# Twenty matrix products into free PSUM banks between the gather and the first expert tile

## The chip, the cores and the metric

The kernel runs on one core of a Trainium2 chip. The metric is the time of one execution on the device in microseconds (us); shorter is better. Three runs of the kernel before took 581.69, 582.30 and 581.66 us. The times below that have a place ("at 154.16") are microseconds from the start of the profiled span.

## The reference

An input x of 8 x 512 rows of 256 numbers goes through two layers, each with a residual and a layer norm:

```
ah = tanh(a); y = scan over time of (y * ah + b * x)
x = layernorm(x + y @ w_out.T + b_out)

logits = x @ router_w.T; probs = softmax(logits)          # 8 experts
top_w, top_i = top_k(probs, 2); top_w = top_w / sum(top_w)
h = gelu(x @ w1[e]); y = h @ w2[e]                         # 256 -> 1024 -> 256
x = layernorm(x + sum over the two experts of top_w * y)
```

The 4096 rows (N) each go to two of the eight experts (E).

## The kernel before, in words

The first stage goes over the input in 16 chunks of 256 rows. TensorE transposes a chunk, VectorE scans it, TensorE projects it, VectorE normalises it, and the normalised rows are stored to HBM twice: as they are, and as a high and a low f16 half (`xh_rows`). TensorE also forms the router logits. These products are f32.

The routing stage works out, on VectorE, the two best experts of each row. `both` (a tile of 128 partitions and 256 columns of f16 zeros and ones) says which experts each row goes to. TensorE multiplies it by a triangle of ones (`from16`, line 576, into bank 5) and by ones (`ones16`, line 577, into bank 4) to count places; VectorE reads bank 4 at line 871 and bank 5 at line 888. Then 64 small products (line 583) sort the rows by expert into tiles of 256, and line 587 transposes the rows' weights, which VectorE copies to `wabT` (line 969, semaphore `wabT_ready`); SP stores them to HBM. The table of which expert each tile has (`expert`) and the number of tiles in use (`used`) are read into registers of each engine that needs them (line 322, called from `tiles_used`, for `used`; lines 591 and 609 for `expert`). `tables_ready` says that both tables stand.

The expert stage has up to 39 tiles (`NJ`); 36 are used here. For each tile j:

- GpSimd gathers the tile's rows from `xh_rows` with two indirect DMAs of 128 rows (`gather`, line 468, each adding 16 to `xg_loaded[j % 2]`), and the rows' weights (`gather_w`, line 480).
- SP transposes the gathered rows with two DMA transposes (`transpose_g`, line 383), which wait until `xg_loaded` is 32 for the first tile; `xgT_ready` says when they are done.
- TensorE's `up` does 48 products of 128x256 f16 against 128 columns (lines 602, 603 and 604: high by high, high by low, low by high), into banks 0 to 3.
- ScalarE's gelu (line 728) and VectorE's split into two f16 halves (lines 980 and 982) follow, four quarters a tile.
- TensorE's `down` does 48 products (lines 620, 621, 622) into banks 6 and 7; ScalarE copies and weights the result (line 737), and GpSimd adds the rows to HBM by indirect DMA (`scatter`, line 491).

The order on each engine is written out by `skewed`: at step s TensorE does `up` of tile s - 1 and then `down` of tile s - 2. GpSimd does, at step s, the gather of tile s, the scatter of tile s - 3 and the weights' gather of tile s - 1, in that order on one queue. ScalarE and VectorE split the weights of the next experts (lines 718 and 941) between the first tiles. In the last stage the rows are read again and normalised.

The change stands in TensorE's program between the wait for `tables_ready` (line 625) and the call of `skewed` for the expert stage (line 626). These are the lines around it:

```
            pe.wait_ge(tables_ready, 1)
            skewed(pe, NJ, [(1, up), (2, down)], last=LAST, there=tiles_used(pe))
```

In `up` of the first tile the waits that stand ahead of the first product are these:

```
                e = pe.value_load(expert[0:1, bass.ds(j, 1)], min_val=0, max_val=E - 1)
                pe.wait_ge(w_ready, e * 2 + 2)
                pe.wait_ge(xgT_ready[u], 32 * (half + 1))
```

Of the kernel before, what the change touches and what calls it, by code (L numbers as in the profile page):

```python
# [41 lines left out]
def skewed(eng, n, stages, first=0, last=0, there=None, unroll=2):  # L42

    looped = [s for s in stages if s[0] is not None]
    deepest = max(lag for lag, _ in looped)
    lo = max(deepest + 2, first)  # L50
    lo += -lo % unroll
    hi = n - last
    hi -= (hi - lo) % unroll

    def straight(steps):
        for s in steps:
            for lag, stage in stages:
                if lag is None:
                    if s < first:
                        stage(s)  # L60
                elif n - last <= s - lag < n:
                    with eng.If(there > s - lag):
                        stage(s - lag, (s - lag) % unroll, (s - lag) // unroll)
                elif 0 <= s - lag < n - last:
                    stage(s - lag, (s - lag) % unroll, (s - lag) // unroll)

    straight(range(lo))
    if hi > lo:
        with eng.Fori(lo // unroll, hi // unroll) as i:
            for v in range(unroll):  # L70
                for lag, stage in looped:
                    stage(i * unroll + (v - lag), (v - lag) % unroll, i + (v - lag) // unroll)
    straight(range(hi, n + deepest))


def build(nc, x, a, b, w_out, b_out, router_w, w1, w2, out, xh_rows, xs_rows, w_rows):
    B, S, D = x.shape
    E, _, H = w1.shape
    N = B * S
    NT = N // P  # L80
# [25 lines left out]
    with ExitStack() as ctx:  # L106
        def sb(name, shape, dt):
            return ctx.enter_context(nc.sbuf_tensor(name, shape, dt))

        def sem(name):  # L110
            return ctx.enter_context(nc.semaphore(name))

        def pair(name, n=2):
            return [sem(f"{name}{u}") for u in range(n)]

        bank = [ctx.enter_context(nc.psum_tensor(f"bank{i}", [P, 512], F32)) for i in range(8)]
# [15 lines left out]
        ones16 = sb("ones16", [P, P], F16)  # L132
# [160 lines left out]
        wabT_ready = sem("wabT_ready")  # L293
        w_stored = sem("w_stored")
        dump_ready = sem("dump_ready")
        xg_loaded = pair("xg_loaded")
# [24 lines left out]
        def tiles_used(eng):  # L321
            return eng.value_load(used[0:1, 0:1], min_val=1, max_val=NJ)
# [195 lines left out]
        def _(pe):  # L518
# [56 lines left out]
            both_v = both[:, :, :].rearrange("p e t -> p (e t)")  # L575
# [4 lines left out]
            for h in range(2):  # L580
                pe.wait_ge(onehot_ready, h + 1)
                for n in range(NH):
                    last = pe.matmul(bank[n % K][:, 0:NQ], row1h[h][:, :, n], col1h[h][:, :, n],
                                     start=(h == 0 and n < K), stop=(h == 1 and n >= NH - K))
# [38 lines left out]
                last.then_inc(down_done, 1)  # L623

            pe.wait_ge(tables_ready, 1)
            skewed(pe, NJ, [(1, up), (2, down)], last=LAST, there=tiles_used(pe))


# [411 lines left out]
```

## Time and profile before

| | us |
|---|---|
| median of 3 runs | 581.69 |
| the runs | 581.69, 582.30, 581.66 |
| the profiled execution | 581.67 |
| its span, from its first instruction to its last | 579.9 |
| TensorE busy in the span | 466.6 (80%) |
| VectorE, ScalarE, GpSimd busy | 338.1, 247.8, 341.1 |
| mean granted clock of TensorE | 0.899 |

The profile is that of one execution. PE is TensorE's products, PEld its weight loads, which overlap the products; a "q" behind an engine's name is its sequencer. The granted clock is TensorE's, as a share of full speed: 1.00 is 2.4 GHz, 0.50 is 1.2 GHz, and a value between is a mean over a stretch that holds both. A product's duration in the timeline holds the time that its last results need to come out, so the pace of a run of products is read from one start to the next. Idle time of an engine stands in brackets with what ended it.

### The profile page before, as it was taken

To read this page: it belongs to the slowest core of one execution; us is meant where nothing else is said; L and a number is where in the kernel's file an instruction comes from. 1 tells how busy PE (TensorE), PEld (TensorE's weight loads), DVE (VectorE), ACT (ScalarE), POOL (GpSimd) and SP (SyncE) were. 2 spreads that over 40 slices of the span, in tenths; PEclk is the share of its full clock that TensorE was granted. 3 is DMA by queue.
4 is the path that set the end of the run, shared out by engine and by line. 5 is a ranking of instruction groups with operands and counts; after the bars stand their busy time and mean duration, and the time that the engine had idled before them with its cause. 6 is when DMAs were issued, how large, how long until landed. Compare 5 with 4: busy or idle time off the path is not lost.

```text
span 579.9 us, 12792 instructions
## 1 busy us (share of the span) xinstructions
PE 466.6 (80%) x3913; PEld 409.8 (71%) x3914; DVE 338.1 (58%) x617; ACT 247.8 (43%) x387; POOL 341.1 (59%) x279
## 2 busy tenths in 40 slices
PE   3887787051399989999999999999999999999200
PEld 2676567041288878888888888888888888888100
DVE  2899996898189985534535445354353453543082
ACT  2365466945086763324334243332332433423154
POOL 6244545115718888776766767677677676764332
PEclk9988977555599999999999999999999999999655
DMA  4876959900322354534534446344354454541578
GB/s 135 300 234 206 316 171 373 350 1 2 91 55 38 59 88 69 91 67 73 81 72 74 71 74 89 66 76 76 72 81 73 73 81 72 78 70 20 93 229 297
DMA packets 88794, 67.28 MB, mean 116 GB/s; under 512 B 45688, under 2 KB 84416, under 8 KB 88768
## 3 DMA queue, kind: packets, MB, share of 16 engines
q1 hardware_dynamic: 62544, 38.84, 24.0%
q0 software_dynamic: 16128, 18.93, 21.8%
q10 hardware_dynamic: 10096, 9.19, 4.7%
q8 instruction: 14, 0.23, 0.2%
q14 instruction: 12, 0.10, 0.1%
HBM read 35.17 MB, written 22.32 MB: 99 GB/s over the span
## 4 chain that ended last, share of the span: by engine, by line
PE 58%; DVE 20%; DMA 6%; POOL 5%; issue 5%; ACT 2%; ACTq 1%; SPq 1%; DVEq 0%; POOLq 0%
PE bank L602 10%; PE bank L603 9%; PE bank L604 9%; PE bank L620 9%; PE bank L621 9%; PE bank L622 9%; DVE wbuf L812 5%; DVE arena L773 3%; POOL arena L468 3%; DVE stats L789 2%; POOL xs_rows L491 2%; DMA arena<-arena 2%; DVE fstats L993 2%; DMA arena<-xh_rows,idx 1%; DMA xs_rows<-arena,idx 1%
## 5 line engine op out<-in xcount | busy, mean ns | idle before, releaser
L602 PE MATMUL bank<-arena,wbuf 128*128 128x256 f16 x576 | 158.3, 275 | 24.5 <-DMA arena<-arena 23.4
L980 DVE TENSOR_SCALAR arena<-arena,hs 128x512 f16<-128x512 f32 x144 | 70.6, 490 | 173.2 <-ACT arena L728 170.1
L491 POOL DMA_INDIRECT xs_rows<-arena,idx x72 | 120.2, 1669 | 80.8 <-ACT arena L737 62.5
L603 PE MATMUL bank<-arena,wbuf 128*128 128x256 f16 x576 | 158.2, 275 | 0.0
L604 PE MATMUL bank<-arena,wbuf 128*128 128x256 f16 x576 | 158.2, 275 | 0.0
L620 PE MATMUL bank<-wbuf,arena 128*128 x576 | 157.0, 273 | 1.0 <-ACT arena L737 1.0
L621 PE MATMUL bank<-wbuf,arena 128*128 x576 | 157.0, 273 | 0.0
L622 PE MATMUL bank<-wbuf,arena 128*128 x576 | 157.0, 273 | 0.0
L728 ACT ACTIVATE arena<-bank,unz 128x512 f32<-128x512 f32 x144 | 98.8, 688 | 94.9 <-PE bank L604 94.1
L982 DVE SCALAR_TENSOR_TENSOR arena<-arena,hs 128x512 f16<-128x512 f32 x144 | 108.3, 752 | 5.1
L468 POOL DMA_INDIRECT arena<-xh_rows,idx x72 | 80.5, 1119 | 35.1 <-issue 33.3
L480 POOL DMA_INDIRECT wsl<-w_rows,idx x72 | 81.5, 1132 | 21.9 <-issue 21.6
L737 ACT ACTIVATE arena<-bank,wsl 128x256 f32<-128x256 f32 x72 | 30.2, 471 | 149.6 <-PE bank L622 149.6
L602 PEld LDWEIGHTS bank<-arena,wbuf 128*128 x576 | 56.8, 99 | 32.9 <-issue 25.9
L620 PEld LDWEIGHTS bank<-wbuf,arena 128*128 128x128 f16 x576 | 56.3, 98 | 7.9 <-issue 1.3
L604 PEld LDWEIGHTS bank<-arena,wbuf 128*128 x576 | 56.8, 99 | 6.9
L603 PEld LDWEIGHTS bank<-arena,wbuf 128*128 x576 | 56.8, 99 | 6.9
L621 PEld LDWEIGHTS bank<-wbuf,arena 128*128 128x128 f16 x576 | 56.3, 98 | 6.6
L622 PEld LDWEIGHTS bank<-wbuf,arena 128*128 128x128 f16 x576 | 56.4, 98 | 6.5
L450 POOL TENSOR_TENSOR wbuf<-wbuf 128x512 f16<-128x512 f32 x16 | 18.9, 1180 | 45.0 <-ACT wbuf L665 45.0
L536 PE MATMUL bank<-wbuf,arena 128*128 128x256 f32 x128 | 39.6, 463 | 6.1 <-DVE arena L773 6.0
L941 DVE SCALAR_TENSOR_TENSOR wbuf<-wbuf,ws 128x2048 f16<-128x2048 f32 x16 | 36.8, 2341 | 1.4 <-ACT wbuf L718 1.2
(144 smaller groups left out, 426.0 us busy)
## 6 DMA issues: line engine op xcount, KB each, us to landing
wbuf<-L_ffn_w SPq DMA_DIRECT2D x16, 1024.0 KB, 6.1
xs_rows<-wbuf ACTq DMA_DIRECT2D x17, 256.0 KB, 5.7
wbuf<-L_attn_x SPq DMA_DIRECT2D x16, 256.0 KB, 3.7
xh_rows<-wbuf ACTq DMA_DIRECT2D x16, 256.0 KB, 6.4
wbuf<-xs_rows SPq DMA_DIRECT2D x8, 512.0 KB, 4.6
out<-wbuf SPq DMA_DIRECT2D x8, 512.0 KB, 3.2
arena<-xh_rows,idx POOLq DMA_INDIRECT x72, 2.8
arena<-arena SPq DMA_TRANSPOSE x72, 3.3
```

The lines of the kernel that those rows point to most:

```text
L468: nc.gpsimd.indirect_dma_start(out=xg[u][:, q, :], out_offset=None, in_=xh_rows, in_offset=bass.IndirectOffsetOnAxis(ap=idx[:, 0, j * SUB ...
L480: nc.gpsimd.indirect_dma_start(out=wsl[u][:, q:q + 1], out_offset=None, in_=w_rows, in_offset=bass.IndirectOffsetOnAxis(ap=idx[:, 1, j * S ...
L491: nc.gpsimd.indirect_dma_start(out=xs_rows, out_offset=bass.IndirectOffsetOnAxis(ap=idx[:, 2, j * SUB + q:j * SUB + q + 1], axis=0), in_=y ...
L602: pe.matmul(o, w_hi, x_hi, start=(dc == 0), stop=False)
L603: pe.matmul(o, w_hi, x_lo, start=False, stop=False)
L604: last = pe.matmul(o, w_lo, x_hi, start=False, stop=(dc == DC - 1))
L620: pe.matmul(o, hh[u][:, hc, c], w_hi, start=(hc == 0), stop=False)
L621: pe.matmul(o, hh[u][:, hc, c], w_lo, start=False, stop=False)
L622: last = pe.matmul(o, hl[u][:, hc, c], w_hi, start=False, stop=(hc == HC - 1))
L728: act.activation(g[:, q, :], bank[q][:, :], ACT.Gelu, scale=unz[:, 0:1]).then_inc(gelu_done, 1)
L980: dve.tensor_scalar(hi, g[:, q, :], hs[:, 0:1], None, ALU.mult).then_inc(hh_done, 1)
L982: dve.scalar_tensor_tensor(out=lo, in0=g[:, q, :], scalar=hs[:, 0:1], in1=hi, op0=ALU.mult, op1=ALU.subtract).then_inc(h_ready, 1)
```

## The change

Behind the wait for `tables_ready`, TensorE waits for `wabT_ready` and for the landing of the first tile's two gathered blocks of rows (`xg_loaded[0]` at 32). Then it does 20 products of `ones16` and `both` of 256 columns, by turns into bank 4 and bank 5. Nothing reads their results. The loads of the tables into TensorE's registers and `up` of the first tile come behind them.

```
--- before.py
+++ after.py
@@ -623,6 +623,10 @@
                 last.then_inc(down_done, 1)
 
             pe.wait_ge(tables_ready, 1)
+            pe.wait_ge(wabT_ready, 1)
+            pe.wait_ge(xg_loaded[0], 32)
+            for n in range(20):
+                pe.matmul(bank[4 + n % 2][:, 0:E * NT], ones16[:, :], both_v, start=True, stop=True)
             skewed(pe, NJ, [(1, up), (2, down)], last=LAST, there=tiles_used(pe))
```

`both_v` is `both` as 128 partitions by E * NT = 256 columns; `ones16` is 128 x 128 f16 ones.

## Rows read from the trace of the kernel before

**Rows 1.** The page: granted clock in 40 slices of 14.5 us; shares of the chain.
```profile
PEclk9988977555599999999999999999999999999655
...
PE 58%; DVE 20%; DMA 6%; POOL 5%; issue 5%; ACT 2%; ACTq 1%; SPq 1%; DVEq 0%; POOLq 0%
```

**Rows 2.** Chain of waits from 146 to 175 us: start us, us, what.
```profile
147.02 2.78 DMA arena<-xh_rows,idx
...
149.91 1.31 SPq L383
151.26 2.65 DMA arena<-arena
153.91 0.25 issue
...
162.17 0.56 issue
162.73 2.00 ACT wbuf L718
...
174.85 3.04 POOL xs_rows L491
```

**Rows 3.** Timeline of TensorE, tile 0 and the start of tile 1.
```profile
154.16 0.39 PE L602 MATMUL bank<-arena,wbuf 128*128 128x256 f16 x1 [21.01 <-DMA arena<-arena]
154.34 0.42 PE L603 MATMUL bank<-arena,wbuf 128*128 128x256 f16 x1
...
159.04 0.42 PE L604 MATMUL bank<-arena,wbuf 128*128 128x256 f16 x1
159.25 0.35 PE L602 MATMUL bank<-arena,wbuf 128*128 128x256 f16 x1
...
159.54 0.27 PE L604 MATMUL bank<-arena,wbuf 128*128 128x256 f16 x1
...
161.84 0.27 PE L604 MATMUL bank<-arena,wbuf 128*128 128x256 f16 x1
...
163.04 0.28 PE L602 MATMUL bank<-arena,wbuf 128*128 128x256 f16 x1 [0.93 <-issue]
```

**Rows 4.** Windows: length, TensorE busy (products), granted clock, DMA share, GB/s.
```profile
154.16:159.39 5.23, 5.23 (x25) 0.50 0.46 95
159.39:162.11 2.72, 2.72 (x25) 1.00 0.18 48
...
36.51:39.92 3.41, 3.41 (x8) 0.50 0.87 299
...
46.75:50.16 3.41, 2.81 (x7) 0.50 0.82 258
...
122.95:132.63 9.68, 9.45 (x64) 0.50 0.01 2
```

**Rows 5.** Who waited for whom on TensorE, 165 to 260 us: total, times, longest.
```profile
PE bank L602 <- DMA arena<-arena: 2.4, 2, 1.7
```

**Rows 6.** Timeline of GpSimd at the first scatter.
```profile
174.85 3.04 POOL L491 DMA_INDIRECT xs_rows<-arena,idx  x1 [13.33 <-ACT arena L737]
```

**Rows 7.** Windows of TensorE in the expert loop: the first of six alike.
```profile
230.00:280.00 50.00, 50.00 (x461) 1.00 0.49 79
```

**Rows 8.** Timeline of VectorE: last read of bank 5, and the copy to wabT.
```profile
114.45 0.42 DVE L888 TENSOR_TENSOR slot<-bank,incl 128x256 f32<-128x256 f32 x1
...
136.23 0.27 DVE L969 COPY wabT<-bank 64x128 f32<-64x128 f32 x1
```

**Rows 9.** Timeline of TensorE: the routing product of the same operands.
```profile
111.08 0.42 PE L577 MATMUL bank<-both,ones 128*128 128x256 f16 x1
```

**Rows 10.** Register loads of TensorE: duration ns min/median/max, first and last start.
```profile
L322 PEldq TENSOR_LOAD <-used x1: 492/492/492, 136.3 to 136.3; - x1
...
L591 PEldq TENSOR_LOAD <-expert x2: 312/315/318, 137.2 to 160.0; - x2
...
L591 PEldq SEQ_ASSERT  x2: 18/18/18, 137.8 to 160.6; - x2
```

## The prediction

> **What bounds the kernel now.** I read the page first. Its clock line is near full speed in the first slices, at 5 (half of full, that is 1.2 GHz of the two levels) through the routing stage, and at 9 from the first expert tile on; its chain of waits gives TensorE 58% of the span [rows 1]. So the expert loop is bound by TensorE, and what a microsecond is worth at its start must be read there. The chain of waits around that start [rows 2] goes: the second gather of tile 0 is issued at 147.02 and has landed 2.78 us later, at 149.80; SP issues the two transposes at 149.91; the last transpose ends at 151.26 + 2.65 = 153.91; 0.25 us later the first product of `up` of tile 0 starts. Before it TensorE had stood idle for 21.0 us [rows 3]. Then `up` of tile 0 is itself on the chain until 162.17, and ScalarE and VectorE go on from its last activation.
>
> The timeline of TensorE in that tile [rows 3] shows two paces for one shape: from the 2nd to the 24th product, 154.34 to 159.04, 22 steps of 0.214 us; from the 27th to the 48th, 159.54 to 161.84, 21 steps of 0.1095 us. The windows say why [rows 4]: granted clock 0.50 from 154.16 to 159.39, 1.00 after. The clock came back 5.23 us after TensorE's first product of the tile. From the first product to the 25th (159.25) the tile took 5.09 us for 24 steps; at the full pace it is 24 x 0.1095 = 2.63. With the 0.07 us lost in the next two steps (0.29 for 0.22, to 159.54), the low clock costs this tile **2.53 us**. That is all that this change can get.
>
> **Where those 2.53 us would go.** `up` of tile 1 starts at 163.04, after a pause of 0.93 us that follows the last activation of tile 0 [rows 3]; its operands were transposed right behind tile 0's. Everything the chain names next, ScalarE's weight split at 162.73, VectorE's, and GpSimd's first scatter at 174.85 [rows 2], hangs on tile 0's end. After that TensorE waits only 2.4 us in two places, on transposed rows, and these end a run of GpSimd work [rows 5]. GpSimd began that run only when ScalarE released the first scatter, after 13.33 us of idling [rows 6]. So both sides move together and the waits do not swallow the gain. From 230 us on TensorE is busy without a gap at clock 1.00; the first 50 us stretch stands for six alike, up to 530 [rows 7]. I count every microsecond saved in tile 0 once, at the end.
>
> **The parts of the change.**
> The wait for `wabT_ready` costs nothing: the copy that signals it ends at 136.50 [rows 8], 13 us before the gather lands.
> The banks are free: VectorE's last read of bank 5 starts at 114.45 [rows 8], bank 4 is read before that, and no later product writes either; so no one waits for the fill.
> The wait for the gathered rows releases TensorE at 149.80. From a landing to a first product TensorE took 0.25 us [rows 2]; I put the first fill product at 150.05. What is queued behind this wait on TensorE is two register loads and tile 0's `up`, and `up` could not start before 154.16 anyway.
> The 20 products have the shape of `up`'s: 128x256 f16 against 128 columns [rows 3, 9]. At the low pace they take 20 x 0.214 = 4.27 us, to 154.32: **0.16 us too late** for tile 0. At the full pace they take 2.2 us. If the clock rises inside them, they end before 154.16 and cost nothing.
> The register loads (which tile count, which expert) were done at 136.3 to 137.8, far ahead [rows 10]; now they come behind the fill. I cost them at nothing: the second expert load was done by 160.6 while tile 0's products still started up to 161.84 [rows 3, 10], so they run beside products queued ahead. Without that cover they cost about 1.5 us (137.8 less 136.3).
> The transposes keep their place; TensorE reading SBUF beside DMA transposes already happens in every tile. No queue of SP or POOL gets an instruction more.
>
> **When the clock rises** is the term that the trace does not show for this place. Three rows bound it. Late: 5.23 us after the first product, as in tile 0 [rows 4], which puts it at 155.28. Early: in the first stage the clock was low from 36.51 to 39.92 and from 46.75 to 50.16, 3.41 us each, with TensorE mostly busy [rows 4]; so 153.46. Gain late: 0.97 us of `up` at half pace lose 0.47, and 0.16 is late: 2.53 - 0.63 = **1.90**. Gain early: **2.53**, as the fill is then done at 153.9. No row excludes a rise later than 155.28; that is a rival. I take the middle, 4.32 us, a rise at 154.37: 0.16 late and 0.03 lost, a gain of **2.35 us**. I lean to the middle because the rows are of the same engine at the same level, and nothing says which is nearer.
>
> **The sum.** The profiled execution took 581.67 us, 579.9 of it span; the median of the runs shown is 581.69, so one stands for the other. 581.67 - 2.35 = **579.3 us**.
>
> **Rivals.**
> A, *the rise comes later than 155.28* (18%). Low stretches of 3.41 and 5.23 us stand in one trace [rows 4], 1.82 apart; if the place is loose by as much again, the rise comes up to 157.1. Its middle, 156.2, leaves 1.88 us of `up` at half pace: 0.92 lost, 0.16 late, a gain of 1.45 and 580.2 us; at 157.1 the gain is 1.0 and the time 580.7. A rise after 156.8 leaves less than 1.16. Against it: the fill is followed by `up` without a gap, one unbroken run of products. "TensorE: Matmul & The Clock Gate" of the Trainium skill, part 1, "What's actually happening", speaks for A: the transition point moves with where the first matmul falls, and one kernel had 6, 11 or 14 slow products. By that rule eight products more or fewer would be slow, an estimate of 0.8 us between executions; the shown times of this kernel lie within 0.64 us, which neither proves nor excludes it.
> B, *no rise by such products* (8%). For it: the 64 small products of the routing stage, 9.45 us busy of 9.68, left the clock at 0.50 [rows 4]. Against it: they are 78 columns wide, the fill has `up`'s 256, and `up` did bring it back. Then tile 0 rises as now, only 0.16 later: 581.8 us, no change.
> C, *the gain is lost before the gapless part* (4%): GpSimd's run, and not tile 0, sets when the rows of the later tiles come. Then the waits of 2.4 us, the longest of 1.7 [rows 5], grow by 2.35, and the time is 581.7. Against it: the 13.33 us of idling ahead of that run [rows 6].
> D, *the register loads fall bare and the clock sinks back* (3%, slower). Place: between the fill and `up`. If TensorE's sequencer cannot run ahead of twenty slow products, the loads start at 154.32, end 1.5 us later, and with 0.25 of start `up` begins at 156.07, 1.9 late. With the clock low all through tile 0 as now that is 581.67 + 1.9 = 583.6 us; with a clock that has risen it is still a gain of 0.6. So it decides only if both happen. The same page of the Trainium skill, in its table at the top, gives TensorE a queue of 64; 20 products and their 20 weight loads fit. The overlap at 160 us agrees.
>
> **How the numbers follow.** The forecast's own range is 1.90 to 2.53 of gain: 579.1 to 579.8, with 67%. The runs differ by up to 0.64 us, and GpSimd's run could come out about that much shorter or longer, so the low end is 581.67 - 2.53 - 0.5 = 578.6. The high end takes in A to its edge: 580.8. B, C and D lie outside (15%). 0.2%, or 1.16 us, is about what a measurement here can tell from no change. Faster by that: the forecast (67%) and A up to 156.8 (15%): 0.82. Same: the rest of A (3%), B and C: 0.15. Slower: D, 0.03.
>
> **What would show it.** Right: 20 products between about 150.0 and 154.3 with the clock at 1.00 by 155.3; `up` of tile 0 from about 154.3 to 159.8 instead of 162.1, nearly all steps at 0.11; the first scatter near 172.5; TensorE gapless at 230 as before. Wrong: a rise still near 159.4 (B), one after 155.3 (A), a gap before `up` with register loads in it (D), or a first scatter that moves while TensorE's waits on transposed rows grow (C).

## The result, and the profile after

The kernel with the 20 products took 579.08 us in the median of 12 runs (577.11 to 581.00), the kernel before 581.78 us in the median of 12 (579.93 to 582.48). The ratio is 0.9957, 95% interval 0.9943 to 0.9970: 2.5 us less, 1.7 to 3.3. Measured twice more, beside the kernels below, the ratio was 0.9970 (0.9953 to 0.9986) and 0.9974 (0.9957 to 0.9992): 1.7 and 1.5 us. The mean of the three is 1.9 us.

The profiled execution took 579.39 us, 577.7 of it span. The page's clock line and shares of the chain (against [rows 1]):

```profile
PEclk9986977555699999999999999999999999999755
...
PE 60%; DVE 18%; DMA 6%; POOL 5%; issue 5%; ACT 2%; ACTq 1%; SPq 0%; DVEq 0%; POOLq 0%
```

The timeline of TensorE, with the fill's first products, tile 0's first and last and tile 1's first (against [rows 3]):

```profile
149.87 0.58 PE L629 MATMUL bank<-both,ones 128*128 128x256 f16 x2 [16.70 <-DMA arena<-xh_rows,idx]
...
154.09 0.42 PE L602 MATMUL bank<-arena,wbuf 128*128 128x256 f16 x1
...
160.09 0.27 PE L604 MATMUL bank<-arena,wbuf 128*128 128x256 f16 x1
161.29 0.28 PE L602 MATMUL bank<-arena,wbuf 128*128 128x256 f16 x1 [0.92 <-issue]
```

Windows of TensorE, cut at the fill's start, tile 0's start, the rise of the clock and tile 1's start (against [rows 4, 7]); columns as there:

```profile
149.87:154.09 4.22, 4.22 (x20) 0.50 0.58 134
154.09:155.86 1.77, 1.77 (x10) 0.50 0.56 114
155.86:161.29 5.43, 4.51 (x41) 1.00 0.36 78
230.00:280.00 50.00, 50.00 (x460) 1.00 0.48 77
```

All 20 products went at the low clock and filled the gap: GpSimd's next gather, which the same transposes release, started at 154.04, and in the profile before it started 0.01 us behind TensorE. So the fill held tile 0 up by some 0.06 us, an estimate. The clock came up at 155.86 and not at 159.39, so tile 0 had 1.77 us of low clock and not 5.23. From tile 0's start to tile 1's it took 7.20 us; before it was 163.04 - 154.16 = 8.88. That is 1.68 us.

The rest of the 2.28 us between the spans is small: tile 0 began 0.07 earlier; from tile 1's first product to the last product of the expert stage 375.60 us stand against 376.23 (0.63 less); the last stage took 0.10 more. The 0.63 was not forecast. 0.4 of it is the shorter wait shown below; the rest is open. What followed on GpSimd and TensorE moved along. GpSimd's first scatter in the timeline (against [rows 6]):

```profile
173.10 3.04 POOL L491 DMA_INDIRECT xs_rows<-arena,idx  x1 [11.87 <-ACT arena L741]
```

TensorE's waits from 165 to 260 us: total, times, longest (against [rows 5]):

```profile
PE bank L602 <- DMA arena<-arena: 2.0, 2, 1.6
```

The scatter comes 1.75 us earlier, and TensorE waits 2.0 us where it waited 2.4: nothing was given back there. The register loads ran beside the fill; in the views of the two lines, with first and last start behind the durations (against [rows 10]):

```profile
L322 PEldq TENSOR_LOAD <-used x1: 492/492/492, 150.3 to 150.3; - x1
...
L591 PEldq TENSOR_LOAD <-expert x3: 307/309/633, 151.1 to 169.8; - x3
...
L591 PEldq SEQ_ASSERT  x2: 18/18/18, 152.0 to 158.9; - x2
```

### The profile page after: what moved, and what is told of

It reads as the page before. It is cut to its first block, busy times and chain, and to the rows that moved or that the text cites. A ratio compares the mean times of both kernels' runs of the same rounds, so it can differ in the third digit from the quotient of the medians.

```text
span 577.7 us, 12833 instructions
## 1 busy us (share of the span) xinstructions
PE 471.6 (82%) x3933; PEld 414.8 (72%) x3934; DVE 338.4 (59%) x617; ACT 248.2 (43%) x387; POOL 340.5 (59%) x279
## 4 chain that ended last, share of the span: by engine, by line
PE 60%; DVE 18%; DMA 6%; POOL 5%; issue 5%; ACT 2%; ACTq 1%; SPq 0%; DVEq 0%; POOLq 0%
PE bank L602 10%; PE bank L603 10%; PE bank L604 10%; PE bank L622 9%; PE bank L620 9%; PE bank L621 9%; DVE wbuf L816 5%; DVE arena L777 3%; POOL arena L468 3%; DVE stats L793 2%; POOL xs_rows L491 2%; DVE fstats L997 2%; DMA xs_rows<-arena,idx 1%; DMA arena<-xh_rows,idx 1%; DMA arena<-arena 1%
## 5 line engine op out<-in xcount | busy, mean ns | idle before, releaser
L536 PE MATMUL bank<-wbuf,arena 128*128 128x256 f32 x128 | 41.2, 478 | 5.6 <-DVE arena L777 5.5
L536 PEld LDWEIGHTS bank<-wbuf,arena 128*128 128x128 f32 x128 | 29.2, 239 | 13.0 <-DVE arena L777 5.5
```

## The experiments

Eleven runs followed. The table has the first profiles of the two kernels and nine of those runs; the two in the routing stage stand at the end of the section. In the table, "low clock" is the time at 0.50 between tile 0's start and tile 1's; both stretches are read from the windows and the timeline of the one profiled execution; the ratio is that of the timed runs against the kernel before in the same batch.

| kernel | fill's first product to the rise | low clock in tile 0 | tile 0 to tile 1 | ratio (95% interval) |
|---|---|---|---|---|
| before | no fill | 5.23 | 8.88 | |
| before again (e8_before) | no fill | 5.74 | 9.12 | 0.9993 (0.9973 to 1.0013) |
| waits alone (e2_waits) | no fill | 3.02 | 7.80 | 0.9993 (0.9971 to 1.0016) |
| 20 products | 5.99 | 1.77 | 7.20 | 0.9957 (0.9943 to 0.9970) |
| 20 again (e1_again) | 2.93 | 0 | 6.33 | 0.9970 (0.9953 to 0.9986) |
| 20 a third time (e10_twenty) | 3.89 | 0 | 6.33 | 0.9974 (0.9957 to 0.9992) |
| 10 products (e4_ten) | 8.41 | 4.29 | 8.42 | 0.9999 (0.9983 to 1.0015) |
| 40 products (e5_forty) | 5.16 | 0 | 6.34 | 1.0002 (0.9985 to 1.0019) |
| 128 from wabT on (e3_long) | 4.43 | 0 | 6.34 | 0.9982 (0.9962 to 1.0003) |
| 128 again (e9_long) | 5.59 | 3.41 | 8.00 | 0.9999 (0.9984 to 1.0015) |
| 50 from the split on (e11_split) | 4.80 | 0 | 6.33 | 0.9964 (0.9946 to 0.9981) |

The fourth column is 6.33 plus 0.49 times the third in every row, to within 0.02: 8.88 - 6.33 = 2.55 for 5.23, 1.47 for 3.02, 1.67 for 3.41. What moves tile 0's time from row to row is its low clock and nothing else. When tile 0 begins does not show in it.

**The changed kernel again** (no edit).

> The changed kernel unaltered, for a second profile and more times. Theory (the clock rises some time after TensorE's first product, and the fill starts that time 4.2 us earlier): the rise comes between 153.3 and 156.7, tile 0 begins between 154.0 and 154.3, the start of tile 1 moves from 163.04 to between 160.4 and 161.5, and the time is 1.5 to 2.6 us under the kernel before. Rival (the place of the rise is fixed against the start of the program, not against the first product): the rise comes at 155.9 again to within 0.2 us.

Windows from the fill's first product to the rise and on to tile 1:

```profile
151.86:154.79 2.93, 2.93 (x14) 0.50 0.63 152
154.79:162.25 7.46, 6.24 (x55) 1.00 0.37 82
```

This execution's first stage was 2 us longer, so the fill began at 151.86, and the two places expected for tile 0 and tile 1 were missed by that. But the rise came at 154.79, 2.93 us after the first product where the first profile had 5.99. A rise fixed to the start of the program falls; so does one fixed to the first product. It is loose.

**The waits without the products.**

```diff
-            for n in range(20):
-                pe.matmul(bank[4 + n % 2][:, 0:E * NT], ones16[:, :], both_v, start=True, stop=True)
```

> The two waits of the change without its 20 products. Theory (the products alone do it): no change from the kernel before within 0.4 us, the rise again about 5 us after tile 0's first product, tile 1 from about 163.0; the register loads now stand bare between the landing and the transposes' end and cost nothing, since 1.5 us fit into 4.1. Rival (part of the gain comes from the waits or from the moved register loads): 0.5 us or more faster.

Windows of tile 0 before and after the rise:

```profile
154.32:157.34 3.02, 3.02 (x15) 0.50 0.45 96
157.34:162.12 4.78, 3.85 (x36) 1.00 0.17 49
```

No change (0.9993), as the theory had it: the products do it. The rise was not 5 us but 3.02 us behind tile 0's first product: without any fill, too, it is loose, and this execution lost 1.47 us where the profile before lost 2.55. The register loads stood bare here and cost nothing: tile 0's first product came 0.25 us after the last transpose (154.08), as in the profile before.

**The kernel before again** (no edit).

> The kernel before, unaltered, for another look at the rise. Theory (the place of the rise in tile 0 is loose from execution to execution): the rise comes 2 to 5.5 us after tile 0's first product, not at 5.23 again, and the stretch from tile 0 to tile 1 is 6.3 us plus 0.49 for each microsecond of low clock, within 0.1. Rival (fixed): 5.2 again, 8.9 us.

```profile
153.83:159.57 5.74, 5.74 (x28) 0.50 0.39 90
159.57:162.95 3.38, 2.46 (x22) 1.00 0.27 73
```

5.74 us in this view of tile 0, a little beyond the expected 2 to 5.5, and 9.12 us to tile 1 against 6.3 + 0.49 x 5.74 = 9.11.

**Ten products.**

```diff
-            for n in range(20):
+            for n in range(10):
```

> 10 products instead of 20, done at 152.0, with 2.1 us of idling before tile 0. Theory (the time from the first product counts, whatever stands idle between): the rise as in the changed kernel, near 155.9, tile 1 from about 161.1, 1.9 us under the kernel before. Rival (the run of products must be unbroken up to the rise): the rise near 159.4 as before and no gain.

Windows: the fill, the idle time behind it, tile 0 before and after the rise:

```profile
149.27:151.30 2.03, 2.03 (x10) 0.50 0.52 138
151.30:153.39 2.09, 0.26 (x2) 0.50 0.63 130
153.39:157.68 4.29, 4.29 (x21) 0.50 0.61 118
157.68:161.81 4.13, 3.21 (x30) 1.00 0.16 47
```

The theory falls. The rise did not follow the fill's first product (8.41 us) but tile 0's (4.29 us), and nothing was gained. A fill that leaves some 2 us idle ahead of the tile brought nothing here.

**Forty products.**

```diff
-            for n in range(20):
+            for n in range(40):
```

> 40 products behind the gather's landing instead of 20. Theory (the fill stands in the way of tile 0 for what it takes beyond 4.2 us): with a rise 2.9 to 6.0 us after the first product (the two profiles of 20), 14 to 28 products go at 0.213 and the rest at 0.11, so the fill takes 5.9 to 7.3 us, tile 0 starts 1.7 to 3.1 us late and then runs warm in 6.3; the start of tile 1 lies 8.0 to 9.4 us behind the transposes' end, against 8.9 in the profile before: no gain left, or 0.5 us slower than before. Rival (products beyond the rise are free because the transposes are late anyway): tile 0 as early as with 20.

Windows: the fill before and after the rise, and tile 0 with the pause behind it:

```profile
149.49:154.65 5.16, 5.16 (x25) 0.50 0.55 127
154.65:156.38 1.73, 1.73 (x18) 1.00 0.67 152
156.38:162.72 6.34, 5.41 (x51) 1.00 0.21 58
```

The fill took 6.89 us and tile 0 began 2.7 us late (45.76 us after the counting product of line 577, against 43.02 with 20). Tile 0 ran at full clock, and the two cancelled: 1.0002. What a fill takes beyond the transposes is paid in full.

**128 products that don't wait for the gather**, run twice.

```diff
-            pe.wait_ge(xg_loaded[0], 32)
-            for n in range(20):
+            for n in range(128):
```

> 128 products that start at wabT's copy (136.5) and don't wait for the gather. Theory: the clock rises 3.4 to 6.8 us after the first of them, the fill ends between 151.2 and 153.2, and tile 0 runs at 0.11 us a product from its first on: tile 1 from 160.5 and the time 2.5 us under the kernel before, 0.3 to 0.7 under the changed kernel's profile. Rival (the rise is not brought by such products but by tile 0's own): the rise stays behind 155.3 and the time is that of the kernel before, as the fill at the low pace would take 27 us and end at 164, then 9 us slower.

> The kernel with 128 products again, now beside the one with 20. In its first profile tile 0 took 6.34 us to tile 1, with no low clock in it. Theory (only tile 0's low clock counts): 6.3 again, and 0 to 0.9 us under the kernel with 20 products, whose two profiles had 6.33 and 7.20; against the kernel before, whose profiles had 8.88 and 9.12, 2.5 us less. Rival (the long fill costs something elsewhere, as its first ratio of 0.9982 against 0.997 for 20 products suggests): slower than the kernel with 20 by 0.5 us or more, and a stretch of its profile shows it.

Windows of the first: low clock, full clock, idle, tile 0:

```profile
136.21:140.64 4.43, 4.43 (x21) 0.50 0.03 7
140.64:152.40 11.76, 11.76 (x108) 1.00 0.23 60
152.40:154.15 1.75, 0.09 (x1) 1.00 0.78 131
154.15:160.49 6.34, 5.41 (x49) 1.00 0.27 64
```

and of the second:

```profile
142.16:153.30 11.14, 11.14 (x103) 1.00 0.25 65
153.30:155.43 2.13, 0.12 (x3) 1.00 0.53 105
155.43:155.82 0.39, 0.39 (x4) 1.00 0.00 0
155.82:159.23 3.41, 3.41 (x18) 0.50 0.46 115
159.23:163.43 4.20, 3.28 (x30) 1.00 0.13 31
```

The first profile went as expected in tile 0, but its time did not: 1.0 us less by the ratio, not clear of no change, where 2.5 were expected. The second profile missed in tile 0 as well. There tile 0's gather landed 0.5 us later than in the profile before (150.29), and the last transpose stands in the chain with 3.44 us instead of 2.65; without any fill it was 2.52 to 3.51 in three profiles, so that the fill slows it is not shown. TensorE stood idle for 2.0 us behind the fill, and the clock, up since 142.16, fell 0.39 us into tile 0 and stayed low for 3.41 us. The gain was lost again: 0.9999. The rival (a cost elsewhere) was right in its number (2.0 us slower than the 20 products by the medians, 581.80 against 579.77), and the place is the gap in front of tile 0. That this happens in a good part of the timed runs is argued from the ratios; two profiles don't show how often. For it speaks the run with 140 products below: in its profile the fill ran up to tile 0 without a gap, and it kept the gain (0.9959).

**The changed kernel a third time, and 50 products from the end of the first two experts' weight split on.**

```diff
-            pe.wait_ge(xg_loaded[0], 32)
-            for n in range(20):
+            pe.wait_ge(w_ready, 4)
+            for n in range(50):
```

> The changed kernel a third time, beside the long fill. Theory: its rise lies 2.9 to 6.0 us after its first product; tile 0 to tile 1 takes 6.3 to 7.2 us; 1.7 to 2.6 us under the kernel before. Rival (the first ratio of 0.9957 overstates it and the second, 0.997, does not): 1.5 to 2.0 us.

> 50 products that start when the first two experts' weights are split (145.6), between the two other fills. Theory: the rise comes 2.9 to 6.0 us after 145.6, so before 151.6; the fill ends between 152.3 and 153.9; tile 0 runs warm from its first product, 6.3 us to tile 1; the time is that of the long fill to within 0.3 us. Rival (a longer idle stretch or a shorter run of products makes the rise fail): low clock in tile 0, more than 6.5 us to tile 1.

Windows with 20: fill to the rise, rise to tile 1.

```profile
149.86:153.75 3.89, 3.89 (x19) 0.50 0.66 135
153.75:160.90 7.15, 5.74 (x51) 1.00 0.33 75
```

Windows with 50: fill before and after the rise, idle, tile 0.

```profile
145.33:150.13 4.80, 4.80 (x23) 0.50 0.27 82
150.13:153.15 3.02, 3.02 (x29) 1.00 0.61 131
153.15:153.70 0.55, 0.13 (x3) 1.00 0.33 61
153.70:160.03 6.33, 5.41 (x48) 1.00 0.38 82
```

Both had tile 0 at full clock. The third run of the 20 was 1.5 us faster than the kernel before: the expected 1.7 to 2.6 was missed, and the rival's 1.5 to 2.0 came. With 50, the rise is well inside the fill and the idle time ahead of tile 0 is half a microsecond. Its time was expected to be that of the long fill and was 2.1 us less (579.70 against 581.80). Its ratio of 0.9964 is not told apart from 0.9974 beside it; no version beat the changed kernel clearly.

**A fill in the routing stage as well.** 72 products behind the counting product, 140 from wabT on.

```diff
+            for n in range(72):
+                pe.matmul(bank[2 + n % 2][:, 0:E * NT], ones16[:, :], both_v, start=True, stop=True)
             for h in range(2):
                 pe.wait_ge(onehot_ready, h + 1)
...
-            pe.wait_ge(xg_loaded[0], 32)
-            for n in range(20):
+            for n in range(140):
```

> 72 products between the counting product and the 64 sorting products, and 140 from wabT's copy on. Theory (the low clock also costs where the sorting products end the chain): the first batch raises the clock before 122.9; if it stays up through the 2.6 us of idling between the two halves, the second half takes about 2.6 us instead of 4.87 and all behind it moves by 2.3 us; tile 0 runs warm as with 128 products. From the counting product to tile 0 40.8 us instead of 43.0, tile 0 to tile 1 6.3 instead of 8.9: 4.5 us under the profile before, some 3.5 us under its median. Rival (the sorting products are bound by their weight loads or by VectorE's one-hots, at either clock): the stretch to tile 0 stays at 43 us and only tile 0's gain is seen.

Windows: the 72 products before and after the rise, then the sorting's first half before and after the fall, and its second half:

```profile
111.06:114.06 3.00, 3.00 (x16) 0.50 1.10 353
114.06:121.00 6.94, 6.49 (x59) 1.00 0.16 51
...
122.74:124.29 1.55, 1.55 (x11) 1.00 0.00 0
124.29:127.66 3.37, 3.37 (x23) 0.50 0.00 0
127.88:132.72 4.84, 4.84 (x33) 0.50 0.00 0
```

The theory falls and the rival stands. The first half's 32 products took 4.92 us (122.74 to 127.66), 1.55 of it at full clock; in the profile before they took 4.90 with none of it. The clock is not what they wait for. From the counting product to tile 0 it took 43.34 us, 43.08 in the profile before. So the ratio of 0.9959 (0.9940 to 0.9978) is put down to tile 0, which ran without low clock.

The page "TensorE: Matmul & The Clock Gate" of the Trainium skill, part 2, "Back-to-back issue gap", gives an isolated product N/2.4 + 2.5 ns at full clock; for 78 columns that is an estimate of 35 ns. The same section says that this under-counts small products which each load weights, and has about 81 ns for 128 columns in such a stream. The trace lies above both, with 1.55 us for 11 products, 0.14 us each, at full clock, in a stream in which each product has a weight load of its own, and the measurement decides. What sets the 0.14 us is not shown.

**The same with 12 more products between the two halves of the sorting.**

```diff
             for h in range(2):
+                if h == 1:
+                    for n in range(12):
+                        pe.matmul(bank[2 + n % 2][:, 0:E * NT], ones16[:, :], both_v, start=True, stop=True)
                 pe.wait_ge(onehot_ready, h + 1)
```

> As the kernel with 72 and 140, with 12 products more between the two halves of the sorting. Theory: if the clock sank between the halves there, it stays up here, and the stretch from the counting product to tile 0 is 2.2 us shorter than the kernel before; if it had not sunk there, no difference to it within 0.3 us. If the clock is low at that place all the same, the 12 products take 2.6 us and delay the second half by as much.

The timeline of TensorE there:

```profile
128.45 2.74 PE L586 MATMUL bank<-both,ones 128*128 128x256 f16 x12
130.98 0.79 PE L589 MATMUL bank<-arena 128*128 128x78 f16 x4
```

Windows from the sorting's first product to the fall, and behind it:

```profile
123.71:126.08 2.37, 2.37 (x16) 1.00 0.00 0
126.08:128.60 2.52, 2.52 (x19) 0.50 0.00 0
```

The clock had fallen at 126.08, the 12 products went at the low pace and held the second half up by 2.1 us (its first product came 7.27 us after the first half's, 5.13 in the profile before). The transposes' end came later still, and tile 0 began 46.02 us after the counting product, 2.7 us more than without the 12: 1.0022 (1.0001 to 1.0043), the only one slower. It is the last of the three cases that the expectation named.

## Why the prediction came out

The time (579.3 forecast, 579.08 measured) was right, the chain behind it in most steps. Two steps missed: the place of the rise, which in the profile lay outside the forecast's own range, and the cost of the low clock, which one execution had sized.

- *What the clock costs tile 0.* 2.53 us in the execution before, and 2.55 by the later profiles (8.88 - 6.33). But I took one execution for the kernel. Without a useful fill the low clock in tile 0 lasted 5.23, 5.74, 3.02 and 4.29 us, mean 4.57, so it costs 0.487 x 4.57 = 2.2 us on the average. By these four the term was 0.3 too large; with 3.02 to 5.74 among only four, their mean is itself loose by about 0.3 us of cost (one standard error), so that size is likely and not shown.
- *When the clock rises.* Forecast 4.32 us after the fill's first product, own range 3.41 to 5.23. The profile had 5.99: rival A (the rise later than 155.28), with 1.77 us of low clock against the 1.88 of its middle. In the two later profiles of the same kernel it was 2.93 and 3.89. So the middle was good as a mean (4.27 over the three) and wrong as a place, and both bounds taken from the rows before were too narrow. The early one, 3.41, was the length of low stretches that began with a fall of the clock, not with a first product. That rule of the page "TensorE: Matmul & The Clock Gate" of the Trainium skill, part 1, "What's actually happening", by which the transition point moves from run to run, is borne out by these runs. The same section has ±500 ns for that move; here it was 3.06 us between the earliest and the latest of three, and the measurement decides. I had given rival A 18%, and it should have been in the forecast's own range.
- *The fill is 0.16 us too late.* Some 0.06 us: the first product came 0.13 us after the landing, not 0.25. Each further product costs its full time (forty products: tile 0 2.7 us late).
- *The register loads cost nothing* and rival D: shown right by their place, 150.3 to 152.0, beside the products.
- *All that is saved arrives at the end* and rival C: from tile 1's first product to the last product of the stage there are 375.6 to 376.2 us in eleven profiles, with tile 1 starting anywhere between 160.5 and 164.2; in two it was longer, 377.7 with 50 products and 377.4 with 72 and 140. C falls for the changed kernel (375.6, 375.8 and 375.9 in its three profiles). In those last two about 1.5 us were lost, and by the way that C names: in the expert stage TensorE waited 3.9 and 3.5 us on transposed rows, in four places, instead of 2.0 to 2.8 in one or two. Why there is open; with 128 products tile 1 began as early (160.49) and nothing was lost.
- *Rival B* (such products bring no rise) falls: in eight profiles the clock rose within a fill of these products.
- *The sum.* With 20 products the low clock left in tile 0 is 1.77, 0 and 0 us: 0.29 us on the average. 2.2 - 0.3 = 1.9 us, the mean of the three ratios; with three and four profiles behind its two terms, the fit may be better than they warrant. The forecast of 2.35 lay 0.45 above that, about 0.3 of it from the first step and the rest from the late rise. The first measurement (2.5 by its ratio) lies above that mean too, so part of the agreement between 579.3 and 579.08 is luck. So it is in the profiled execution: there tile 1 began 1.75 us earlier and not 2.35, and the 0.63 that was not forecast made up for it.

## What to carry to other kernels

Where the granted clock is low at the start of a long run of products, price it as half of the low time, from several profiles, for the rise moves by microseconds between executions. Fill the idle time in front of the run with products that nobody reads, started by the event that starts the last wait, and make them end when the real ones can begin: too few and the idle time behind them undoes it, too many and the real work waits. Check first that the products to be sped up go faster at full clock at all.

## What the runs showed of the hardware that was not expected

- A clock that is up can fall just after the work begins: with 128 products it fell 0.39 us into tile 0, behind 2.0 us of idling, and cost 1.67 us. In another execution of the same kernel 1.7 us of idling went by without a fall.
- It can fall while TensorE is busy: in the sorting products it fell 1.55 us after their start (122.74 to 124.29), with no idle time in them and 2.2 us of it ahead of them. In the run with 12 products more it fell 2.37 us after their start, behind 1.8 us of idling.
- The rise came 2.93 to 5.99 us after a fill's first product in the seven profiles of the table with 20 products or more.
- From the counting product to tile 0, the chain took 42.8 to 44.5 us in profiles with no product in its way; from the issue of tile 0's transposes to its first product it was 4.1 to 5.1 us. That is part of the spread of the runs. The last stage is another part: from the expert stage's last product to the end of the span it took 40.1 to 42.2 us, whatever the kernel (before 40.7 and 41.9; 20 products 40.8, 42.2 and 40.9). So the time of one profiled execution can hide or feign an effect of 2 us, and only the timed runs say what a version gains.
